# Cross-attention and feed-forward: the probabilities turned by DMA instead of on TensorE

## The diff under test

The exponentials are split to two fp16 parts where they lie, in SBUF, in the same tick (ScalarE high, VectorE low), into `p_parts`, double buffered. One crossbar transpose by DMA per head, 128 x 768 fp16 (196,608 bytes), issued from the SyncE queue one tick later, writes both parts turned into `pt`; TensorE reads them from there. `probs` has one buffer instead of two, and `v_rest` shares the memory of `y_in`, which adds two waits. The loop over the middle steps is written out on all engines.

```diff
--- before.py
+++ after.py
@@ -45,7 +45,7 @@
 T_PAIR = 4
 H_PAIR = 2 * HEADS
 FILLS = H_PAIR // 4
-LAG_T, LAG_V = 1, 2
+LAG_V = 2
 TICKS = H_PAIR + 6
 MM_TICK = {4: 15, 2: 13}
 STACK_INC = 16 * 3
...
@@ -180,13 +180,13 @@
         split = sb("split", [P, 4, 2 * P], F32R)
         stacks = sb("stacks", [P, 2, 4, 2, 2 * P], F32R)
         v_parts = sb("v_parts", [P, 2, HEADS, 3, VP], BF16)
-        v_rest = sb("v_rest", [P, 2, HEADS // 2, HD])
-        probs = sb("probs", [P, 2, 3 * P])
-        pt_hi = sb("pt_hi", [P, 2, 3 * P], F16)
-        pt_lo = sb("pt_lo", [P, 2, 3 * P], F16)
+        probs = sb("probs", [P, 3 * P])
+        p_parts = sb("p_parts", [P, 2, 2, 3 * P], F16)
+        pt = sb("pt", [P, 2, 6, P], F16)
         heads_out = sb("heads_out", [P, 2, 4, VP])
         quotient = sb("quotient", [P, 2, 4])
         y_in = sb("y_in", [P, dim])
+        v_rest = y_in[:].rearrange("p (t h d) -> p t h d", t=2, h=HEADS // 2)
         neg_max = sb("neg_max", [P, 2, 2])
         in_stats, y_stats = sb("in_stats", [P, 2, 6]), sb("y_stats", [P, 2, 6])
         in_moments, y_moments = sb("in_moments", [P, 2, 2]), sb("y_moments", [P, T_PAIR, 2])
...
@@ -243,6 +245,10 @@
         def heads(i, t):
 
             return H_PAIR * i + t - HEADS
+
+        def turns(n):
+
+            return 16 * (n // 2 + 1)
 
         def fills(i, g):
 
...
@@ -425,7 +431,17 @@
                     source = row(x_pair, i - 1)
                 sp.dma_start(x_att[:, tiles], source).then_inc(x_att_loaded, 16)
 
+            def turn_probs(i, t):
+                n = heads(i, t)
+                sp.wait_ge(p_lo_done, n + 1)
+                if n >= 2:
+                    sp.wait_ge(pv_done, n - 1)
+                sp.dma_start_transpose(pt[:, t % 2], p_parts[:, t % 2].rearrange("p a n -> p (a n)")
+                                       ).then_inc(pt_loaded[t % 2], 16)
+
             def attention(i, t, step):
+                if t - 1 in step.heads:
+                    turn_probs(i, t - 1)
                 if t == 8 and step.batches >= 1:
                     load_batch(i, 1)
                 if t == 24 and step.batches == 2:
...
@@ -499,7 +515,7 @@
                 store(i, step)
 
             run(1, SECOND, FIRST)
-            with sp.Fori(2, pairs) as i:
+            for i in range(2, pairs):
                 run(i, MIDDLE, MIDDLE)
             run(pairs, LAST_HEADS, MIDDLE)
             run(pairs + 1, LAST, LAST_HEADS)
...
@@ -554,31 +570,22 @@
                                    s[:, 0, tile * P:(tile + 1) * P], s[:, 1, :], start=True, stop=True)
                 mm.then_inc(scores_done, 1)
 
-            def turn_probs(i, t):
-
-                pe.wait_ge(exp_done, 2 * heads(i, t) + 2)
-                if not none(heads(i, t)):
-                    pe.wait_ge(pt_lo_done, heads(i, t))
-                for n in range(3):
-                    mm = pe.transpose(pt_ps[:, n * P:(n + 1) * P], probs[:, t % 2, n * P:(n + 1) * P], ident[:])
-                mm.then_inc(pt_done, 1)
-
             def values(i, t):
                 if t % 8 == 0:
 
                     pe.wait_ge(v_ready, 2 * batch(i, 0) + t // 8 + 1)
 
-                pe.wait_ge(pt_lo_done, heads(i, t) + 1)
+                pe.wait_ge(pt_loaded[t % 2], turns(heads(i, t)))
                 if not none(heads(i, t)):
                     pe.wait_ge(pv_reduced, heads(i, t))
                 for tile, blocks in enumerate((((0, 0),), ((1, 0), (2, 1)))):
                     for n, (b, keys) in enumerate(blocks):
-                        for part in (pt_hi, pt_lo):
+                        for part in range(2):
                             mm = pe.matmul(pv_ps[:, tile * 3 * VP:(tile + 1) * 3 * VP],
-                                           part[:, t % 2, b * P:(b + 1) * P],
+                                           pt[:, t % 2, 3 * part + b],
                                            v_parts[:, keys, t % HEADS].rearrange("p a v -> p (a v)"),
-                                           start=(n == 0 and part is pt_hi),
-                                           stop=(n == len(blocks) - 1 and part is pt_lo))
+                                           start=(n == 0 and part == 0),
+                                           stop=(n == len(blocks) - 1 and part == 1))
                 mm.then_inc(pv_done, 1)
 
             def turn_y(i, tile, step):
...
@@ -720,18 +725,21 @@
                 if tile != step.y_tiles[0]:
 
                     dve.wait_ge(turned, y_use(i, tile, step))
+                else:
+
+                    dve.wait_ge(v_ready, 2 * batch(i, step.batches) + (2 if step.batches == 0 else 1))
                 dve.tensor_scalar(y_in[:], x_att[:, tile, :], y_moments[:, tile, 0:1],
                                   y_rstd[:, tile:tile + 1], ALU.subtract, ALU.mult).then_inc(y_normed, 1)
 
             def mask_scores(i, t):
                 dve.wait_ge(scores_done, heads(i, t) + 1)
-                if not none(heads(i, t) - 1):
-
-                    dve.wait_ge(pt_done, heads(i, t) - 1)
+                if not none(heads(i, t)):
+
+                    dve.wait_ge(p_lo_done, heads(i, t))
                 dve.sem_inc(dve_passed, 1)
 
                 for tile, (lo, hi, m) in enumerate(((0, P, P), (P, 3 * P, 0))):
-                    dve.tensor_tensor_reduce(probs[:, t % 2, lo:hi], score_ps[:, tile * 2 * P:tile * 2 * P + hi - lo],
+                    dve.tensor_tensor_reduce(probs[:, lo:hi], score_ps[:, tile * 2 * P:tile * 2 * P + hi - lo],
                                              mask[:, m:], -SCALE, -NEG, ALU.add, ALU.min,
                                              neg_max[:, t % 2, tile:tile + 1]).then_inc(masked, 1)
 
...
@@ -749,10 +757,10 @@
                                   yt_hi[:, :, cols].bitcast(F32), ALU.subtract).then_inc(turn_lo_done, 1)
 
             def split_probs_lo(i, t):
-                dve.wait_ge(pt_hi_done, heads(i, t) + 1)
-                dve.scalar_tensor_tensor(out=pt_lo[:, t % 2, :], in0=pt_ps[:, 0:3 * P], scalar=P_SCALE,
-                                         in1=pt_hi[:, t % 2, :], op0=ALU.mult, op1=ALU.subtract
-                                         ).then_inc(pt_lo_done, 1)
+                dve.wait_ge(p_hi_done, heads(i, t) + 1)
+                dve.scalar_tensor_tensor(out=p_parts[:, t % 2, 1, :], in0=probs[:], scalar=P_SCALE,
+                                         in1=p_parts[:, t % 2, 0, :], op0=ALU.mult, op1=ALU.subtract
+                                         ).then_inc(p_lo_done, 1)
 
             def collect_head(i, t):
 
...
@@ -833,8 +841,8 @@
                             mask_scores(i, t)
                         if part == 1 and fill_at(t, step) is not None:
                             split_qk_lo(i, fill_at(t, step))
-                        if part == (2 if step.fed else 1) and t - LAG_T in step.heads:
-                            split_probs_lo(i, t - LAG_T)
+                        if part == 2 and t in step.heads:
+                            split_probs_lo(i, t)
                         for j in gates_ended(t, part, step):
                             gated(i, j, step)
                         if part == 2 and t - LAG_V in step.heads:
...
@@ -897,7 +905,7 @@
             def exponentials(i, t):
                 for tile, (lo, hi) in enumerate(((0, P), (P, 3 * P))):
                     act.wait_ge(masked, 2 * heads(i, t) + tile + 1)
-                    p = probs[:, t % 2, lo:hi]
+                    p = probs[:, lo:hi]
                     act.activation(p, p, ACT.Exp, bias=neg_max[:, t % 2, tile:tile + 1], scale=-1.0
                                    ).then_inc(exp_done, 1)
 
...
@@ -924,12 +932,13 @@
                                ).then_inc(turn_hi_done, 1)
 
             def split_probs_hi(i, t):
-                act.wait_ge(pt_done, heads(i, t) + 1)
-                if not none(heads(i, t) - 1):
-
-                    act.wait_ge(pv_done, heads(i, t) - 1)
-                act.activation(pt_hi[:, t % 2, :], pt_ps[:, 0:3 * P], ACT.Copy, scale=P_SCALE
-                               ).then_inc(pt_hi_done, 1)
+                n = heads(i, t)
+                act.wait_ge(exp_done, 2 * n + 2)
+                if n >= 2:
+
+                    act.wait_ge(pt_loaded[t % 2], turns(n - 2))
+                act.activation(p_parts[:, t % 2, 0, :], probs[:], ACT.Copy, scale=P_SCALE
+                               ).then_inc(p_hi_done, 1)
 
             def values_first(i, b, half):
 
...
@@ -968,10 +977,9 @@
                     for part in range(3):
                         if part == 0 and fill_at(t, step) is not None:
                             split_qk_hi(i, fill_at(t, step))
-                        if part == 1 and t - LAG_T in step.heads:
-                            split_probs_hi(i, t - LAG_T)
                         if part == 1 and t in step.heads:
                             exponentials(i, t)
+                            split_probs_hi(i, t)
```

(26 more changed lines are left out.)

## The computation

```python
# x, ctx: (16, 256, 512) fp32; 16 heads of 32; hidden 2048
def layer(x, ctx, w_gate, w_up, w_down):
    q, k, v = heads(layernorm(x)), heads(ctx), heads(ctx)
    s = where(key > query, -inf, q @ k.T * 32 ** -0.5)     # causal, 256 x 256 per head
    x = x + merge(softmax(s) @ v)
    y = layernorm(x)
    g = y @ w_gate.T
    return x + (g * sigmoid(g) * (y @ w_up.T)) @ w_down.T
```

## The kernel as it stood

| | |
|---|---|
| time, three runs | 1512.32 us (1511.31 to 1513.2) |
| span of the profiled execution | 1512.9 us |
| TensorE busy | 1420.8 us (94%) |
| VectorE / ScalarE / GpSimd busy | 68% / 37% / 50% |
| chain that ended last, TensorE's share | 71% |
| share of `pt_ps` L563 (the transposes of the probabilities) in it | 5% |
| DMA queue of the kernel | 201.92 MB, 43.2% of the 16 engines' span |
| granted TensorE clock | 0.96 to 1.00 in every stretch from 189 us on |

### One profiled run, no edit

One profiled execution on the slowest core, in us unless ns is written; L12 is line 12 of the kernel. 1 busy time (PEld: TensorE's weight loads), 2 busy tenths in 40 slices (PEclk: granted clock), 3 DMA queues, 4 the chain that ended last, 5 costly groups with the idle time before them and its releaser, 6 DMA issues.

```text
span 1512.9 us, 27234 instructions
## 1 busy us (share of the span) xinstructions
PE 1420.8 (94%) x8256; PEld 1152.3 (76%) x8256; DVE 1026.8 (68%) x2618; ACT 558.0 (37%) x1229; POOL 756.4 (50%) x453
## 2 busy tenths in 40 slices
PE   7798889999999999999899998999999999999998
PEld 5587768777778777787687876877777877778797
DVE  5779867776477765778557775777647777564466
ACT  5455424432334323444244432443334442431111
POOL 1256554454455454455455454455545545445555
PEclk9999989999999999999999999999999999999999
DMA  7665636353443435444363443535254353522263
GB/s 260 219 209 153 192 110 181 112 154 91 163 144 113 142 97 184 138 126 140 113 184 104 134 137 126 176 112 154 91 167 144 114 141 95 191 93 97 97 208 114
DMA packets 103322, 216.31 MB, mean 143 GB/s; under 512 B 16656, under 2 KB 47376, under 8 KB 102288
## 3 DMA queue, kind: packets, MB, share of 16 engines
q1 hardware_dynamic: 99728, 201.92, 43.2%
q10 hardware_dynamic: 3456, 12.58, 2.3%
HBM read 150.99 MB, written 8.39 MB: 105 GB/s over the span
## 4 chain that ended last, share of the span: by engine, by line
PE 71%; DVE 10%; issue 8%; POOL 5%; DMA 3%; SPq 1%; ACT 0%; DVEq 0%; POOLq 0%; ACTq 0%
PE down_ps L618 20%; PE gate_ps L635 18%; PE up_ps L635 17%; PE pt_ps L563 5%; PE pv_ps L577 4%; PE score_ps L553 3%; POOL gu_lo L1044 3%; PE turn_ps L526 2%; POOL dn_lo L1050 2%; DVE y_in L723 2%; DMA gu_raw<-gu_dram 2%; DVE x_in L697 2%; PE score_ps L547 1%; DVE heads_out L772 1%; SPq L398 1%
## 5 line engine op out<-in xcount | busy, mean ns | idle before, releaser
L1044 POOL TENSOR_TENSOR gu_lo<-gu_raw,gu_hi 128x1024 fp32r<-128x1024 f32 x121 | 292.3, 2416 | 153.3 <-DMA gu_raw<-gu_dram 152.3
L1036 POOL TENSOR_TENSOR h_lo<-h_full,h_hi 128x512 fp32r<-128x512 f32 (+1 forms) x144 | 179.5, 1247 | 241.0 <-ACT h_hi L960 240.6
L931 ACT ACTIVATE pt_hi<-pt_ps 128x384 f16<-128x384 f32 x256 | 124.9, 488 | 330.3 <-PE pt_ps L563 329.7
L734 DVE CUSTOM_DVE_ANT_0 probs<-score_ps,mask 128x128 f32<-128x128 f32 (+1 forms) x512 | 161.6, 353 | 124.2 <-PE score_ps L553 105.6
L635 PE MATMUL gate_ps<-yt_hi,gu_hi 128*128 128x512 f32 (+1 forms) x576 | 222.7, 387 | 14.7 <-DVE h_full L787 8.1
L1050 POOL TENSOR_TENSOR dn_lo<-dn_raw,dn_hi 128x1024 fp32r<-128x1024 f32 x72 | 172.8, 2400 | 121.4 <-PE down_ps L618 115.6
L635 PE MATMUL gate_ps<-yt_lo,gu_hi 128*128 128x512 f32 (+1 forms) x576 | 223.9, 389 | 0.0
L635 PE MATMUL gate_ps<-yt_hi,gu_lo 128*128 128x512 f32 (+1 forms) x576 | 223.7, 388 | 0.0
L635 PE MATMUL up_ps<-yt_lo,gu_hi 128*128 128x512 f32 (+1 forms) x576 | 220.7, 383 | 0.0
L635 PE MATMUL up_ps<-yt_hi,gu_lo 128*128 128x512 f32 (+1 forms) x576 | 220.7, 383 | 0.0
L635 PE MATMUL up_ps<-yt_hi,gu_hi 128*128 128x512 f32 (+1 forms) x576 | 216.8, 376 | 3.9 <-DVE h_full L795 3.9
(11 more groups left out here) (97 smaller groups left out, 2466.7 us busy)
## 6 DMA issues: line engine op xcount, KB each, us to landing
gu_raw<-gu_dram SPq DMA_DIRECT2D x128, 512.0 KB, 3.5
stacks<-split SPq DMA_DIRECT2D x720, 64.0 KB, 2.0
dn_raw<-dn_dram SPq DMA_DIRECT2D x72, 512.0 KB, 3.6
x_in<-x_dram SPq DMA_DIRECT2D x16, 512.0 KB, 5.8
ctx_in<-ctx_dram SPq DMA_DIRECT2D x16, 512.0 KB, 7.7
out_dram<-x_ffn SPq DMA_DIRECT2D x30, 256.0 KB, 3.6
x_att<-x_dram SPq DMA_DIRECT2D x7, 1024.0 KB, 5.5
x_ffn<-x_att SPq DMA_DIRECT2D x7, 1024.0 KB, 4.9
```

What stands on the lines that cost most here:

```text
L734: dve.tensor_tensor_reduce(probs[:, t % 2, lo:hi], score_ps[:, tile * 2 * P:tile * 2 * P + hi - lo], mask[:, m:], -SCALE, -NEG, ALU.add, A ...
L931: act.activation(pt_hi[:, t % 2, :], pt_ps[:, 0:3 * P], ACT.Copy, scale=P_SCALE).then_inc(pt_hi_done, 1)
L1036: pool.tensor_tensor(h_lo[:, j % per, columns(step)], h_full[:, j % 2, columns(step)], h_hi[:, j % per, columns(step)].bitcast(F32), ALU.s ...
L1044: pool.tensor_tensor(gu_lo[:, j % 2].rearrange("p u k n -> p (u k n)"), raw, gu_hi[:, j].bitcast(F32).rearrange("p u k n -> p (u k n)"), A ...
```

## On the chip

The kernel now needs 23.0% more time.

The changed kernel takes 1860.25 us (median of four executions, 1856.59 to 1863.87) against 1512.32 us: 1.2303 times the time before, 95% interval 1.2283 to 1.2324, or 348 us more. The forecast was slower, at 1566 us, in a range that ended at 1750 us.

What follows compares the result with a forecast made beforehand. TensorE was taken to set the time through the middle of the run, at one head per tick of about 5 us. 1512 - 84 (transposes leaving) + 138 (waits in fills) = 1566 us, range 1435 to 1750 us.

Steps and rivals of the forecast that it cites:

- 138 us of waiting in 60 filling ticks: TensorE before the values: waits 1.5 to 3.1 us per fill, say 2.3 us, in 60 fills (720 copies by twelve).
- the transposes on TensorE are worth 84 us: TensorE's chain: three transposes hold 0.33 us per head; over 256 heads 84 us leave, if nothing else takes the time.
- the transpose of a filling tick can be issued only 10.4 to 12 us into the tick: SyncE queue: twelve stack copies take 8.70 us, so that head's transpose is issued 10.4 to 12 us after tick start.
- it lands 3.5 us after issue: DMA landing: estimated 3.5 us after issue, like a 512 KB load, not 2.0 us like a stack copy.
- TensorE wants it after 12.4 us and so waits 2.3 us: TensorE in fills: wants the transpose two and two thirds shortened ticks in, about 12.4 us; waits 1.5 to 3.1 us.
- the splits stay about as long and only read SBUF instead of PSUM: ScalarE and VectorE: the two splits, 488 and 553 ns each before, stay about as long, reading SBUF.
- writing out the loop is worth next to nothing: Loop over the middle steps: writing it out should be worth next to nothing.
- the probability buffers are held with the transfer: Probability buffers: they come free with the same transfer, so ScalarE and VectorE are held with it; no size given.
- with transposes landing in 2 us and waits of 0 to 1.5 us the kernel would take 1445 us: Strongest opposite case: landing in about 2 us, most of the 84 us kept, about 1445 us; chance of faster 0.32.
- if a transpose holds the queue for several microseconds the time passes 1700 us: SyncE queue: held several microseconds per transpose, the queue itself sets the tick and time passes 1700 us; no separate chance.

## Looking back

### Why the time went up, and why by more than forecast

The main cause: the crossbar transposes, one per head, share SyncE's in-order queue with the twelve copies that refill the score stacks every fourth head. The copies take 7.7 to 9 us to issue, so the transpose of the head of such a filling tick is issued 11.0 us after the tick began (a tick is TensorE's time for one head) and lands 4.3 us later, while TensorE wants it after 11.2 us. In the tick shown it waits 4.12 us. In the whole kernel TensorE stood 367 us before the products with the values, where it had not stood before. Issuing the same copies three at a time between the transposes brought the kernel from 1860 to 1617 us. The same spreading without transposes in the queue made a kernel 43 us slower (1481 to 1524 us), so the copies didn't get cheaper by it. Keeping the block whole and moving it behind that one transpose gave 1750 us.

The account by TensorE's time, over the spans of the two profiles (1512.9 and 1858.0 us): it is idle 334 us more (426 against 92) and busy 11 us more (1431.8 against 1420.8).

The forecast was 1512 - 84 + 138 = 1566 us: 84 us of transposes off TensorE, and 138 us of waiting in 60 filling ticks, 2.3 us in each. The step that failed is the wait. That it comes, and where, was right; its size was not: 367 us were measured before the values instead of 138. Two things were put at nothing and weren't: the clock, by which TensorE was busy 11 us more instead of 84 less, and the low split out of SBUF.

The account by runs, each line the difference of two of them, in this order of the steps:

| from, to | us |
|---|---|
| kernel before, loop written out: 1512 to 1481 | -31 |
| transposes off TensorE, splits from SBUF in the head's own tick, no transfers: 1481 to 1527 | +46 |
| transposes by DMA, copies spread: 1527 to 1617 | +90 |
| copies in one block ahead of the transposes: 1617 to 1860 | +243 |

Point by point:

- That the transposes on TensorE are worth 84 us (256 heads at 0.33 us in the chain). No run isolated it, but the size is borne out. In the changed kernel a tick without a wait lasts 4.02 us (1203.63 to 1207.65), where most ticks of the kernel before last 4.4 us. With no transposes anywhere and the low split's first operand in PSUM, TensorE was busy 958 us in the six middle steps instead of 1016, at nearly the same clock: 57 us for 192 heads, 0.30 each.
- That the transpose of a filling tick can be issued only 10.4 to 12 us into the tick. Right for most: 11.0 us in the tick shown, 11.5 in the median of the middle steps. Not for the first head of a step: there the stores of the step before and the wait for their landing stand ahead of the copies too, the transpose is issued 18 to 21 us into the tick, and TensorE waits 11.9 us in the mean, 71 us in six steps. The forecast had nothing for this.
- That it lands 3.5 us after issue. Right over all heads, 3.6 us in the median, though up to 13.7 us; for the heads of filling ticks the median is 4.3 us, 0.8 us over the forecast.
- That TensorE wants it after 12.4 us and so waits 2.3 us. Mis-sized too. The forecast took two and two thirds ticks at a mean of some 4.65 us; the mean of the middle steps holds waits and longer ticks. The ticks between two waits last 4.0 to 4.5 us, so the value is wanted after 11.2 us, in the tick shown and in the median, and the wait shown is 4.1 us. Over the six middle steps TensorE's idle time went from 40 us (1072 less 1032 busy) to 265 us (1311 less 1046), 4.7 us more for each of their 48 filling ticks. A shorter tick makes the same late transfer later still: what TensorE saved in the ticks without a wait it gave back in the next wait.
- What was left out altogether, the clock. In the six middle steps each of the 36 waits of 4 us and more is followed by a stretch at half clock (in the tick shown granted 0.50, where 1.00 stood before the wait, at a cost of 3.0 us). There TensorE is busy 1046 us in the changed kernel and 993 us with the copies spread, on the same instructions, at clocks of 0.89 and 0.97: 53 of the 189 us by which these steps differ.
- That the splits stay about as long and only read SBUF instead of PSUM. Wrong, and dear: without any transfers the kernel took 1527 us, where the forecast's sum, with the loop written out, gives 1397 (1481 less 84). The high split did stay (488 and 524 ns). The low split has two operands in SBUF now and is held while GpSimd works there: 843 ns in the mean instead of 553. Without any transfers, reading its first operand from PSUM again took the kernel from 1527 to 1452 us, 75 us; putting both splits a tick later, so that VectorE doesn't wait for ScalarE inside the tick, took it to 1489 us, 38 us. Both together would give about 1414 us if they added up, an estimate; it wasn't tried.
- That writing out the loop is worth next to nothing. Wrong: 31 us, 2.1%. A turn of the loop cost 5.4 us: TensorE stood 2.55 and 0.97 us in the turn shown, and over the six turns it was idle 2.6 us and busy 2.8 us more in each, at a clock of 0.98 against 1.00.
- That the probability buffers are held with the transfer. Right: ScalarE waited 312.9 us for landings before it could write the next high part, and VectorE 416.4 us for ScalarE behind it.
- That with transposes landing in 2 us and waits of 0 to 1.5 us the kernel would take 1445 us. The terms don't give that: 60 waits of 0.75 us are 45 us, and 1512 - 84 + 45 is 1473.
- That if a transpose holds the queue for several microseconds the time passes 1700 us. The time came out there, but by another way: the issue of a transpose holds the queue 1.2 us, and it is the copies ahead of it that hold it longest. Its place in the order does hold what stands behind: SyncE waited 211 us until TensorE had read a turned buffer and 89 us until a low part was ready. With the copies spread the first of these is 31 us, so most of it goes with TensorE's late ticks.

What stays open is the last 90 us, from 1527 to 1617 us, of a kernel whose transposes stand behind three copies at most but for the start of a step. In the middle steps of that pair TensorE is idle 46 us more and busy 14 us more. It stands 80 us before the values there, against 1 us without transfers, and 35 of these lie at the first head of a step, behind the stores. What makes the others late, SyncE's time (1.2 us for each of 256), the 50.4 MB of traffic, or the landing itself, isn't settled: a kernel that issued every transpose and let TensorE wait for none took 1649 us, but it made SyncE wait for each landing, and ScalarE then waited 224.3 us for late copies. No run issued the transposes or the copies from another engine's queue, or moved the stores, and none kept `v_rest` in memory of its own.

### What to carry to other kernels

Before work is moved from a full engine to a DMA, lay out the queue that will issue it: what stands ahead of it in program order at the moment when its data are ready, how long that takes to issue, and when the reader will want it at the new, shorter pace, not at the old mean pace. Look at the start of a step by itself, where stores and waits stand in the same queue. Small copies in a burst cost the queue as much as large loads or more (here 0.64 us each for 64 KB, against 0.33 to 0.63 us for a load of 512 KB), and a wait of 4.1 us on TensorE was followed by 3.0 us lost to the lower clock. When an operand moves from PSUM to SBUF, look at what GpSimd is doing at that time, since VectorE may then stand for the length of its instruction; and time each part of a change that comes in a bundle, since here a gain of 31 us hid inside a loss of 348.

### What the runs showed of the hardware

- A crossbar transpose of 128 x 768 fp16 (196,608 bytes) from SBUF to SBUF held the SyncE queue for 1.2 us and landed in 3.6 us in the median (2.7 to 13.7). The kernel's DMA queue was busy 43.2% of 1512.9 us before and 53.4% of 1858.0 us after: 338 us more of the sixteen engines' time for 50.4 MB, 149 GB/s, where the rest goes at 201.92 MB in 653.6 us, 309 GB/s. The Trainium skill, "Advanced Engine Details and Errata", section "X-Bar Transpose (TRN2)", has transposes as fast as regular DMAs; in this kernel they took about twice the engines' time for a byte, waiting for the other packets included, and the measurement decides.
- A VectorE operation with two operands in SBUF took 0.56 us alone and up to 2.8 us beside GpSimd's 2.4 us operations; with one operand in PSUM none of 256 took over 0.56 us.
- TensorE's granted clock fell from 1.00 to 0.50 after a wait of 4.1 us and stood there for the 4.5 us behind it; in the 4 us after that it was 0.81.
- A loop on all engines cost 5.4 us per turn, in a program of 38 ticks a turn: 2.6 us of it TensorE standing, 2.8 us a longer busy time at a clock of 0.98 instead of 1.00.
